# The weight preparation of a fused transformer layer, moved into the first tile of its first feed-forward

## The diff under test

Only the first four units of w1 and w3 (two of them turned), all of w2's unpacking and scaling, and the first tile's layer norm stay in a block of their own. The other units, the turning of w2 and the signs run in the first tile's steps of the feed-forward, in the two PSUM banks that its x tiles use. The row scales' way through memory lies at the end of that tile. The attention's buffers share their place with the unpacked w2, and are cleared once it has been turned.

```diff
+class Prep:
+
+
+
+    def __init__(self, sb, sem, io, W):
+        self.io, self.W = io, W
+        self.packed = [sb(f"packed_up{i}", [P, DC, GROUP], I32) for i in range(RING)]
...
+    def turn(self, nc, u, bank):
+
+        n, _ = rows_of(u // 2)
+        nc.tensor.wait_ge(self.deq_ready, u + 1)
+        for k in range(DC):
+            last = nc.tensor.transpose(bank[:, k * P:k * P + n], self.nib[u % RING][0:n, k].rearrange("p h c -> p (h c)").bitcast(F32),
+                                       self.W["ident"][0:n, 0:n])
+        last.then_inc(self.deq_turned, 1)
...
+    def high_part(self, nc, u, bank):
+
+        n, cols = rows_of(u // 2)
+        nc.scalar.wait_ge(self.deq_turned, u + 1)
+        nc.scalar.copy(self.W["up_hi"][u % 2][:, :, cols], bank.rearrange("p (k n) -> p k n", k=DC)[:, :, 0:n]).then_inc(self.hi_done, 1)
+
+    def low_part(self, nc, u, bank):
+
+        n, cols = rows_of(u // 2)
+        nc.vector.wait_ge(self.hi_done, u + 1)
+        nc.vector.tensor_tensor(self.W["up_lo"][u % 2][:, :, cols], bank.rearrange("p (k n) -> p k n", k=DC)[:, :, 0:n],
+                                self.W["up_hi"][u % 2][:, :, cols], ALU.subtract).then_inc(self.lo_done, 1)
...
+    def turn2(self, nc, m, bank):
+
+        n, _ = rows_of(m)
+        d2 = self.W["deq2"].rearrange("p (j n) -> p j n", j=4)
+        for j in range(4):
+            last = nc.tensor.transpose(bank[0:n, j * P:(j + 1) * P], d2[:, j, m * P:m * P + n], self.W["ident"][:, :])
+        last.then_inc(self.tr2_ready, 1)
...
+def first_weights(nc, sem, io, W, q):
...
+            chain = Chain(dve, q.row_chain, W["dve_apart"])
+            dve.wait_ge(x_ready, 16)
...
+            for u in range(2):
+                q.unpack(nc, u)
+            normalise_rows(nc, dve, xin, mv, rstd, rstd_ready, 1, xn_ready)
-            for r in pieces:
+            for i, r in enumerate(pieces):
                 nc.vector.tensor_scalar(deq2_int[:, r, 0, :], packed2[:, r, :], 4, None, ALU.arith_shift_right)
                 nc.vector.tensor_scalar(deq2_int[:, r, 1, :], packed2[:, r, :], 28, 28, ALU.arith_shift_left,
                                         ALU.arith_shift_right).then_inc(nib2_ready, 1)
+                if i == 1:
+                    for u in range(2, RING):
+                        q.unpack(nc, u)
+            for u in range(2):
+                q.low_part(nc, u, bank[u])
             for i in range(ON_POOL, PIECES):
                 dve.wait_ge(nib2_ready, i + 1)
                 scale_piece(nc.vector, i)
...
             residual(0)
-            load_in(1)
+            for m in range(2, HC):
+                for w in range(2):
+                    q.load(sp, 2 * m + w)
+                if m == 2:
+                    with nc.allow_non_contiguous_dma("one scale per row"):
+                        for name, at, n in (("qs", 0, DC), ("ks", DC, 1), ("vs", DC + 1, 1), ("os", DC + 2, DC)):
+                            sp.dma_start(q.par_scale[:, at:at + n], io[name].rearrange("(c p) -> p c", p=P)).then_inc(q.par_ready, 16)
+                    for u in range(2):
+                        q.load_row(sp, u)
+                if m == 4:
+                    load_in(1)
+                q.load_row(sp, m)
+                if NS - 1 == m:
+                    break
+            for w in range(2):
+                q.load(sp, 2 * (HC - 1) + w)
+            sp.wait_ge(q.sign_out, DC)
+            sp.dma_start(io["o_scratch"], q.o_sign.rearrange("p k d -> p (k d)").bitcast(F32)).then_inc(q.o_stored, 16)
+            sp.wait_ge(q.row_ready, 1)
+            with nc.allow_non_contiguous_dma("one scale per row"):
+                sp.dma_start(io["row_scratch"].rearrange("(c p) -> p c", p=P), q.row_scale[:, DC + 1:NS]).then_inc(q.row_stored, 16)
+            sp.wait_ge(q.row_stored, 16)
+            sp.dma_start(W["vo_scale"][:, :], io["row_scratch"][None, :].to_broadcast([P, KVD + D])).then_inc(q.row_back, 16)
             store(0)
...
-            rstd_of(1, 0)
+            for u in range(RING, UNITS_UP):
+                if u == 2 * RSTD_STEP:
+                    rstd_of(1, 0)
+                    pool.wait_ge(rstd_ready, 1)
+                q.scale(nc, u)
+            pool.wait_ge(q.tr2_ready, HC)
+            for i in range(2):
+                nc.gpsimd.memset(W["qst"][i][MAXROW:P, :, :, :], 0.0).then_inc(W["rows_set"], 1)
+                nc.gpsimd.memset(W["kst"][i][MAXROW:P, :], 1.0).then_inc(W["rows_set"], 1)
+            pool.wait_ge(W["rows_set"], 4)
             with pool.Fori(0, NT - 2) as z:
...
+            row_chain.enter(SUB + FIT_LINKS)
+
+            def weights_on(m):
+                if m == 0:
+                    for u in range(2):
+                        q.low_part2(nc, u, x_bank[u])
+                elif m + 1 < HC:
+                    q.low_part2(nc, m + 1, x_bank[0])
+                if m + 2 < HC:
+                    for w in range(2):
+                        q.unpack(nc, 2 * m + 4 + w)
+                if m < NS:
+                    q.row_stats(nc, row_chain, m)
+                else:
+                    q.row_scales(nc, row_chain)
+
             xT_low(0)
+            for w in range(2):
+                q.low_part(nc, 2 + w, x_bank[w])
             main(0, None, True)
+            dve.wait_ge(q.row_back, 16)
             with dve.Fori(0, NT - 2) as z:
                 main(z + 1, z, True)
             main(LAST, LAST - 1, False)
@@ -1029,7 +1040,12 @@
...
             for signal in (h_hi_done, scaled, v_placed):
                 act.sem_inc(signal, FREE)
+            def weights_on(m):
+                if m == 0:
+                    for u in range(2):
+                        q.high_part2(nc, u, x_bank[u])
+                elif m + 1 < HC:
+                    q.high_part2(nc, m + 1, x_bank[0])
+                if m + 2 < HC:
+                    for w in range(2):
+                        q.to_float(nc, 2 * m + 4 + w)
+                if 1 <= m:
+                    q.sign_copy(nc, m - 1, x_bank[1])
+                if m < NS:
+                    q.take_sign(nc, m)
+
             act.wait_ge(ones_set, 1)
             xT_high(0)
+            for w in range(2):
+                q.high_part(nc, 2 + w, x_bank[w])
             main(0, None, True)
+            act.wait_ge(q.row_ready, 1)
             with act.Fori(0, NT - 2) as z:
                 main(z + 1, z, True)
             main(LAST, LAST - 1, False)
@@ -1136,12 +1169,51 @@
...
+            def first_main():
+                for w in range(2):
+                    pe.wait_ge(xT_lo_done, 3 + w)
+                    q.turn(nc, 2 + w, x_bank[w])
+                up(0, 0)
+                for u in range(2):
+                    pe.wait_ge(q.lo_done, 3 + u)
+                    q.turn2(nc, u, x_bank[u])
+                for m in range(1, HC - 1):
+                    pe.wait_ge(q.lo_done, 2 * m + 2)
+                    up(0, m)
+                    pe.wait_ge(q.lo2_done, 1 if m == 1 else m + 1)
+                    q.turn(nc, 2 * m + 2, x_bank[0])
+                    if m == 1:
+                        pe.wait_ge(q.lo2_done, 2)
+                    else:
+                        pe.wait_ge(q.sign_out, m - 1)
+                    q.turn(nc, 2 * m + 3, x_bank[1])
+                    pe.wait_ge(q.lo2_done, m)
+                    down(0, m - 1)
+                    pe.wait_ge(q.lo_done, 2 * m + 3)
+                    q.turn2(nc, m + 1, x_bank[0])
+                    pe.wait_ge(q.lo_done, 2 * m + 4)
+                    q.turn_sign(nc, m - 1, x_bank[1])
+                pe.wait_ge(q.lo_done, UNITS_UP)
+                up(0, HC - 1)
+                pe.wait_ge(q.sign_out, NS - 1)
+                q.turn_sign(nc, NS - 1, x_bank[1])
+                pe.wait_ge(xn_ready, 1)
+                pe.wait_ge(q.lo2_done, HC)
+                turn(1, 0)
+                pe.wait_ge(q.sign_out, NS)
+                turn(1, 1)
+                down(0, HC - 2)
+                for s in range(2):
+                    pe.wait_ge(xT_lo_done, SUB + s + 1)
+                    turn(1, 2 + s)
+                down(0, HC - 1)
+
...
-            "qst": [sb(f"qst{i}", [P, HALVES, REP, TT], BF16) for i in range(2)],
-            "kst": [sb(f"kst{i}", [P, SEQ], BF16) for i in range(2)],
+            "deq2": sb("deq2", [P, PR * 2 * GROUP], F32),
             "vst": [sb(f"vst{i}", [P, QT, 2 * HD], F32) for i in range(2)],
             "q_ready": [[sem(f"q_ready{i}{h}") for h in range(HALVES)] for i in range(2)],
             "k_ready": [sem(f"k_ready{i}") for i in range(2)],
@@ -1921,8 +1992,13 @@
             "qk_scale": sb("qk_scale", [P, DC + 1], F32),
             "vo_scale": sb("vo_scale", [P, KVD + D], F32),
         }
-        weight_prep(nc, sem, io, W)
-        ffn_project(nc, sem, W, io["x"], io["x1"], io["qparts"], io["kparts"], io["vaug"])
+        W["qst"] = [W["deq2"][:, i * QWORDS:(i + 1) * QWORDS].bitcast(BF16).rearrange("p (a h t) -> p a h t", a=HALVES, h=REP)
```

(180 more changed lines are left out.)

177 lines of the change are left out of this document (31 added, 146 removed).

## What the kernel has to compute

```python
def bitnet_linear(x, weight, scale_param):
    s = jnp.maximum(jnp.mean(jnp.abs(weight), axis=1), 1e-08)
    y = jnp.einsum('bsi,oi->bso', x, jnp.sign(weight / s[:, None]))
    return jnp.nan_to_num(y * (s * scale_param)[None, None, :], nan=0.0, posinf=1000000.0, neginf=-1000000.0)
...
    W1 = dequant_q40(w1, s1, hidden, dim)      # hidden 1376, dim 512
    W3 = dequant_q40(w3, s3, hidden, dim)
    W2 = dequant_q40(w2, s2, dim, hidden)
    h = jax.nn.silu(x @ W1.T) * (x @ W3.T)
    return h @ W2.T
...
    x = x + 0.5 * _L0_ffn_ref(_layernorm(x, axis=-1), ...)
    x = x + _L0_attn_ref(_layernorm(x, axis=-1), ...)    # q, k, v, o by bitnet_linear, 32 heads, 8 kv heads
    x = x + 0.5 * _L0_ffn_ref(_layernorm(x, axis=-1), ...)
```

## The kernel as it stood

| | |
|---|---|
| time, median of 3 runs | 1775.02 us (1773.33 to 1776.18) |
| profiled execution | 1774.31 us, its span 1772.5 us |
| TensorE busy | 1624.2 us (92%) |
| VectorE, ScalarE, GpSimd busy | 1054.6 us (59%), 809.4 us (46%), 184.2 us (10%) |
| mean granted clock of TensorE | 0.965 |
| TensorE busy in 0 to 100 us of the span | 42.3 us |
| the same in 100 to 200 us | 95.0 us |
| load of the first tile of x, issue to landing | 8.1 us |

### One profiled run, no edit

How to read it: one execution, slowest core, us unless ns; L and a number is a source line. 1 busy time by engine, 2 the same in 40 slices (tenths; PEclk the granted TensorE clock), 3 DMA queues, 4 the chain that set the end, 5 groups by cost and what they waited for, 6 DMA issues and landing times. The chain is left out here.

```text
span 1772.5 us, 24751 instructions
## 1 busy us (share of the span) xinstructions
PE 1624.2 (92%) x8186; PEld 755.3 (43%) x8268; DVE 1054.6 (59%) x1434; ACT 809.4 (46%) x1443; POOL 184.2 (10%) x198
## 2 busy tenths in 40 slices
PE   5369999999978999999999999999986599999998
PEld 3335656565522333333333333333334355565655
DVE  7822444534467887888888888888819632322212
ACT  5511232222305777777777777777761112111111
POOL 5120021111200001211000000000006400000000
PEclk9779999999968999999999999999989799999999
DMA  3310112113110101111111110111024400101010
GB/s 99 107 55 1 48 52 76 42 38 89 55 35 10 32 24 41 35 34 53 33 32 32 32 32 24 30 32 32 1 96 145 152 1 25 47 21 50 13 35 24
DMA packets 84392, 80.51 MB, mean 45 GB/s; under 512 B 31649, under 2 KB 62561, under 8 KB 83937
## 3 DMA queue, kind: packets, MB, share of 16 engines
q1 hardware_dynamic: 84320, 79.57, 14.4%
HBM read 51.35 MB, written 27.79 MB: 45 GB/s over the span
## 5 line engine op out<-in xcount | busy, mean ns | idle before, releaser
L1347 DVE TENSOR_REDUCE at_negmax<-at_max 128x1 f32<-128x1024 f32 x512 | 609.0, 1215 | 123.4 <-PE at_max L1555 118.3
L1481 ACT ACTIVATE at_prob<-at_s 128x512 f32<-128x512 f32 x990 | 538.3, 597 | 196.9 <-PE at_s L1586 179.5
L1586 PE MATMUL at_s<-qst,kst 128*128 128x512 bf16 x910 | 289.1, 385 | 9.7 <-ACT at_prob L1481 3.8
L1555 PE MATMUL at_max<-kst,qst 96*128 96x512 bf16 x1024 | 277.3, 390 | 17.0 <-DVE at_negmax L1347 11.2
L1596 PE MATMUL at_o<-at_prob,vst 128*32 128x512 f32 x2048 | 273.6, 606 | 6.6 <-issue 2.4
L1586 PEld LDWEIGHTS at_s<-qst,kst 128*128 128x128 bf16 x990 | 81.7, 97 | 307.4 <-ACT at_prob L1481 275.3
L556 DVE SCALAR_TENSOR_TENSOR ffn_h<-ffn_up,up_scale,ffn_sil 128x512 f32<-128x512 f32 (+1 forms) x44 | 33.0, 750 | 227.0 <-ACT ffn_sil L593 227.0
L1555 PEld LDWEIGHTS at_max<-kst,qst 96*128 96x128 bf16 x1024 | 97.3, 98 | 149.0 <-DVE at_negmax L1347 51.2
L625 PE MATMUL ffn_up<-ffn_xT_hi,up_hi 128*128 128x512 f16 (+1 forms) x352 | 134.5, 382 | 1.4 <-DVE ffn_xT_lo L546 1.4
L1093 PE MATMUL f_up<-f_xT_hi,up_hi 128*128 128x512 f16 (+1 forms) x352 | 134.5, 382 | 1.4 <-DVE f_xT_lo L881 1.4
L1093 PE MATMUL f_up<-f_xT_lo,up_hi 128*128 128x512 f16 (+1 forms) x352 | 134.2, 381 | 0.0
(11 more groups left out here) (204 smaller groups left out, 1873.7 us busy)
## 6 DMA issues: line engine op xcount, KB each, us to landing
qst<-qparts SPq DMA_DIRECT2D x192, 64.0 KB, 2.2
qparts<-f_parts SPq DMA_DIRECT2D x12, 384.0 KB, 2.5
xin<-in_x SPq DMA_DIRECT2D x4, 1024.0 KB, 8.1
xres<-in_x SPq DMA_DIRECT2D x4, 1024.0 KB, 5.2
x<-xres SPq DMA_DIRECT2D x4, 1024.0 KB, 4.9
attn_out<-at_out SPq DMA_DIRECT2D x16, 256.0 KB, 2.6
op_res<-x SPq DMA_DIRECT2D x16, 256.0 KB, 2.8
x<-op_res SPq DMA_DIRECT2D x16, 256.0 KB, 2.0
```

The costliest lines, as they stand in the source:

```text
L1347: nc.vector.tensor_reduce(negmax[half][:, col:col + 1], max_bank[j % 2][:, :], AX.X, ALU.max, negate=True).then_inc(max_read, 1)
L1481: nc.scalar.activation(prob[n % 2][:, h, :], bank_of(s, wide), ACT.Exp).then_inc(exp_done, 1)
L1555: last = nc.tensor.matmul(max_bank[j % 2][:, half * TT:(half + 1) * TT], qst[i][0:SROWS, t // SUB, h, t % SUB * P:(t % SUB + 1) * P], kst[ ...
L1586: nc.tensor.matmul(bank_of(s, wide), kst[i][:, kt * P:(kt + 1) * P], qst[i][:, half, h, :], start=True, stop=True).then_inc(s_ready, 1)
```

## Timing with the edit

The kernel now needs 2.5% less time.

The kernel after takes 1730.89 us (median of 4 runs, 1730.19 to 1732.61) and the kernel before, beside it, 1775.24 us. The ratio is 0.9753, with a 95% interval of 0.9736 to 0.977: 44 us less. The profiled execution took 1731.17 us.

A forecast was written before the change was run, and what follows sets the result against it. It took the weight preparation as bound by chains between engines and the first tile by TensorE. Earlier start -63, transposes +25, ring stalls +5 and row scales +4 sum to -29 us: 1746 us, range 1734 to 1763.

The forecast's parts named there:

- The price of the transposes: First tile: 41 moved blocks of four transposes, some 0.6 us a block with the switches, add 25 us.
- TensorE keeps the pace of the tile: First tile's steps: TensorE has about 10.4 us of work, VectorE and ScalarE 6 to 7 us, so TensorE sets the pace.
- stalls of the ring: First tile: 5 us allowed for stalls of the two x banks passing between TensorE, ScalarE and VectorE.
- The slow case: First tile: bank passing sets steps at 17 us instead of 10.4, clock halved; about 1785 us; chance of slower 0.03.
- The start: Before first tile: first block ends near 33 us, first up product starts near 44 us, 63 us earlier.
- The row scales' wait: Before second tile: VectorE waits for a round trip of some 13 us, of which 4 us reach TensorE.

## Looking back

### Why the prediction was too cautious

Forecast were 1746 us, 29 us less than before, and at best 1734 us. It took 1730.89 us, 44 us less. The direction and the mechanism held: the preparation's work went beneath a tile that TensorE paces. The sizes of its terms did not.

- **Main cause of the outcome.** The first up product starts at 38.06 us instead of 107.01 us, 69.0 us earlier, and of that the first tile gives back only 17.6 us and the second 6.6 us. The runs split it. Two waits at the old border between the blocks were worth 21.2 us: with them alone taken out of the kernel before it took 1753.4 us (8.7 us for the clearing ahead of the ones, the rest for the row scales' way through memory and the clock). The overlap gave the other 23 us, by the difference of that kernel and the kernel after, and the 6.5 us that the kernel loses again to the same row scales one tile later are already taken off them. The overlap with the old waits left in was not run, so the split holds for this order of the steps.
- **The price of the transposes was mis-sized: 25 us forecast, 17 to 18 us measured.** This is the largest miss, and with the start below it put the time outside the range. The forecast took 0.6 us for each of the 41 moved blocks of four transposes, from a row of 1.04 us for two blocks plus something for the switches between transposes and matmuls. The 1.04 us holds the modelled end of the last transpose, during which the next matmul already runs; from start to start two blocks take 0.87 us, and the switches cost nothing that the trace shows beyond it. 41 x 0.435 = 17.8 us. With every moved block issued twice, the tile's step grew from 9.73 to 11.48 us, the price of four blocks again.
- **TensorE keeps the pace of the tile: right.** The forecast had 10.4 us for a step and 6 to 7 us of work for VectorE and ScalarE. The step takes 9.73 us; in the 40 us from 60 to 100 us VectorE is busy for 23.7 us and ScalarE for 22.5 us, which is 5.8 and 5.5 us of a step. Of the 5 us allowed for stalls of the ring (the two PSUM banks that pass from TensorE to ScalarE to VectorE and back) 2.3 us came, and doubling the transposes brought no new wait. The slow case that the forecast named, steps of 17 us set by this ring, did not come. Its 1785 us does not follow from those steps either: nine steps, 6.6 us longer each, would add 59 us to 1746 us.
- **The start was forecast at 44 us and came at 38.1 us.** The forecast let the first block end near 33 us, though its terms add up to 31.2 us; it ended at 30.8 us. Its x, put at 8.1 us to land, was there 5.8 us after its load was issued (0.73 to 6.51 us); the 8.1 us is the median of the four x loads of the kernel before, not its first, which took 8.8 us. VectorE's scaling of w2, put at 2 x 2.3 us, took 3.14 us for both parts. Against that, two shifts of 0.28 us took 2.33 and 2.63 us, 4.4 us more together, for which the forecast had no term. From the end of the block to the first up product the forecast had about 10 us; it took 7.3 us.
- **The clock was left out.** In the kernel before, TensorE starts the tile at a granted clock of 0.50 (1.2 GHz) and keeps it until about 111 us, after a stretch in which it was busy for only 1.9 us of 20 (80 to 100 us); its first 48 matmuls take 12.29 us against 10.18 us at 1.00 (2.4 GHz). In the kernel after the first 24 take 5.18 us, full pace. That is 2.1 us of gain without a term. A pause alone does not bring the clock down: in the kernel after, TensorE is idle for 15.75 us up to 31.47 us and the clock stays at 1.00. What decides it there is open.
- **The row scales' wait: the mechanism right, the size 4 us against 6.5 us.** VectorE waited 5.97 us and TensorE stood still for 4.7 us, near the 4 us forecast. What was missing is that the granted clock then falls to a mean of 0.58 for the 4 us from 160 us on, worth another 1.7 us. With VectorE's wait moved to the first reader of the scales both vanish: 6.5 us at the start of the attention, and 8.4 us by the times of the whole kernel (1722.45 us). The rest of that, about 2 us, lies in later stages that the change leaves alone and that vary as much among the traces; what varies there stays open.

On the row scales: the Trainium skill, in "DMA: Bandwidth & Descriptors", "Rules for kernel authors", says that a strided last dimension becomes one descriptor for each element. The trace agrees on the count: this store of 640 four-byte values gives 656 packets under 512 B, 16 more than its values. It does not show that these packets make it slow. In the kernel before, 78 to 88 us in 40 slices, with the time from issue to landing in the last line:

```profile
DMA  0000650000000000000000000000000000000000
DMA packets 656, 0.00 MB, mean 0 GB/s; under 512 B 656, under 2 KB 656, under 8 KB 656
row_scratch<-row_scale SPq DMA_DIRECT2D x1, 2.5 KB, 10.5
```

The packets occupy the DMA engines in two slices of 0.25 us, and SyncE sees the store end some 9 us after them. The kernel after has the same picture: SyncE waits from 141.64 to 151.51 us, 9.9 us, and the DMA engines are idle from 143.5 us on. A store of 1024 KB lands in 4.7 us there (median). What fills the time behind the packets is open.

As a sum: forecast -63 + 25 + 5 + 4 = -29 us; by the trace -69.0 + 17.6 (transposes 17.0 in the tile, waits 2.3, the clock -2.1, and 0.4 unnamed) + 6.6 = -44.8 us.

### What to carry to other kernels

A stage of chains, in which every engine waits for the next, can be cheap as a filler in a stage that one engine paces: it costs little more than what it puts on that engine, here 17 us and 2.3 us of waits for 50 us that left the path (the first up product at 38.1 us instead of 88.4 us with the whole preparation ahead). Price small instructions on the pacing engine from start to start, not by the length that a row shows, which includes a tail that the next instruction covers.

Before moving a whole stage, look at what the border between the stages waits for. Here two small edits at it (a buffer set first, a load waited for one tile later) gave 21 of the 44 us; and a slow round trip that is moved along with the rest should be waited for where its result is first read, which is worth 6.5 us more than the change as it stands.

### What the runs showed of the hardware that was not expected

An integer shift on VectorE, 128x256, takes 0.28 us by itself, and in the first block of the kernel after it took 2.33 and 2.63 us, both times about as long as one of the two scalings that GpSimd ran beside it. The timeline of the kernel after, 0 to 60 us:

```profile
17.91 4.88 POOL L320 TENSOR_TENSOR deq<-deq,gscale 128x1280 f32<-128x1280 f32 x2 [3.37 <-ACT deq L401]
18.06 2.33 DVE L184 TENSOR_SCALAR nib<-packed_up 128x256 int32<-128x256 int32 x1
...
20.31 2.63 DVE L185 TENSOR_SCALAR nib<-packed_up 128x256 int32<-128x256 int32 x1
22.86 0.28 DVE L184 TENSOR_SCALAR nib<-packed_up 128x256 int32<-128x256 int32 x1
```

The Trainium skill, in "SBUF — State Buffer", "SBUF: two separate sides", says that the two engines share a pair of ports as an exclusive lock, held for a whole instruction while the other waits, where VectorE's operation runs in a two-port mode or has two inputs in SBUF. Which mode the shifts run in is not shown, but the times fit such a lock: the two shifts end at 20.39 and 22.94 us, about where GpSimd's two scalings end (half of 4.88 us after 17.91 us, and 22.79 us). In the kernel before, where one scaling of GpSimd takes 1.04 us, a shift beside it takes 1.13 us (at 29.61 us). In the tile the same shifts take 0.28 us each, since GpSimd has nothing to do until they are over.

The granted clock does not fall in the first tile of the kernel after, though 1.74 of the 9.73 us of each step are now transposes of 128 columns. Up to 164 us it fell only once, after the hole of 4.7 us, and not in or after the idle stretch of 15.75 us ahead of the tile.
